# Joined stage of a graph block: causal convolution as diagonal-matrix products on PE, one Silu step for both halves, small chunk items in another order

## The chip, the cores and the metric

The kernel runs on one NeuronCore of a Trainium2 chip. The metric is the device time of one launch in microseconds, the median of several runs. Engines are named as in the profile: PE (TensorE), DVE (VectorE), ACT (ScalarE), POOL (GpSimd), SP (SyncE, which here only issues DMAs).

## The reference, cut to what matters

A graph block of 6250 nodes and 100000 edges: a graph attention, a Mamba layer over the nodes in an order given by their degree, a linear attention, and a mixture of experts behind them. The change lies in the Mamba layer:

```python
def _mamba(xs, in_proj_w, conv_w, conv_b, x_proj_w, dt_proj_w, dt_proj_b, A_log, D_param, out_proj_w):
    xz = xs @ in_proj_w.T
    xc, z = jnp.split(xz, 2, axis=-1)
    K = conv_w.shape[1]                                # 4 taps
    xp = jnp.pad(xc, ((K - 1, 0), (0, 0)))
    xc = sum((xp[k:k + n] * conv_w[:, k] for k in range(K))) + conv_b
    xc = jax.nn.silu(xc)
    dbc = xc @ x_proj_w.T
    dt = jax.nn.softplus(dbc[:, :DT_RANK] @ dt_proj_w.T + dt_proj_b)
    ...
    dA = jnp.exp(dt[:, :, None] * A)
    dBx = (dt * xc)[:, :, None] * Bm[:, None, :]
    # scan over the nodes for 16 states: h = dA*h + dBx, y = h @ C
    y = y + xc * D_param
    y = y * jax.nn.silu(z)
    return y @ out_proj_w.T
```

At the same time the graph attention sums, for each node, `proj[src] * attn` over its edges (a segment sum with a softmax over the edges).

## The kernel before, in words

The program has four stages, one behind the other. The change touches only the second, `stage_both`, which joins two computations so that each fills the other's gaps: the selective scan of Mamba, and the edge sums of the graph attention. On the profile it reaches from about 655 to 2415 us.

**Tiling.** Features lie on partitions (256 features are two halves of 128), nodes along the row: 14 chunks of 448 nodes (`NCH`, `CH`). A chunk is 16 steps, one for each state of the scan, and each step also handles one group of 512 edges. `chunk(g, c, first, final)` is written once for each engine; chunk 0 and chunk 13 are written out, and the 12 between are a loop whose body holds two. No scheduler moves anything: each engine runs its own list in order and waits on semaphores written by hand.

**What every step does.** The names are those of the functions.

- DVE: `weigh` (L1329, the gathered rows by their attention weight), `score_sum`, `drives` (L1264), `leaky`, two halves of `scan` (L1272), `logits` (L1316), `gather_up` (L1337, twice) and `read_out` (L1280). `weigh` of a group waits for its exponential from ACT.
- ACT: two `decays` (L1025, Exp), the one-hot rows of the group three steps ahead (L1050 twice, L1053), `exponential` of the next group (L1069), its share of the weighing (L1080, four), `save` (L1029), and last `bring` (L1062), which copies the one-hot matrix that PE has turned from the PSUM bank `work_ps` to SBUF.
- PE: `sum_rows` (L890), `spread_b` (L814), `add` (L829, and L827 once a chunk), `target_scores` (L853), `turn_one_hot` (L867, into `work_ps`), `spread_c` (L818).
- POOL: the indirect gathers (L746). SP: the loads of indices and targets.

**The small chunk items.** Between these, each step holds at most one item that prepares chunk g+1 or finishes chunk g-1. An item on PE writes the same bank `work_ps` as `turn_one_hot`, so before it PE waits until `bring` of that step has emptied the bank; then ACT, next in its list, waits for the item and copies it out; only then come ACT's decays of the next step. The items before the change, by step:

- 1, 2: `out_rows` (L839) and ACT's `out_row` (L1034) for chunk g-1
- 3, 4: `turn` (L786) and `turned` (L962); 5 to 8: `in_proj` (L795), read by `conv_in` (L974, steps 5 and 6) and `gate` (L983, Silu, steps 7 and 8)
- 6, 7 on DVE: `convolve`, four taps of one half each (L1235, L1238), read by ACT's `conv_out` (L989, Silu with the bias, steps 7 and 8)
- 9: `x_proj` (L803), `split_high` (L995, L998); 10, 11: `dt_proj` (L809), `dt_in` (L1003, L1004)
- 11, 12, 13 on ACT alone: `exp_dt`, `one_dt`, `log_dt` (L1009, L1013, L1017); 14, 15 on DVE: `dt_out` (L1244, L1246, L1251) and `dt_x`; 0 on DVE: `gated` (L1287)

Silu, Ln and Exp lie in different tables of ACT. The profile shows a load (ACT_TABLE_LOAD) before a Silu, an Exp or a Ln that follows one of another kind, and none before Copy, Identity, Abs or Relu.

Ahead of chunk 0 a prologue does the items of chunk 0 one after the other, and then the first one-hot rows.

Of the kernel before, what the change touches and what calls it, by code (L numbers as in the profile page):

```python
# [21 lines left out]
P = 128  # L22
# [492 lines left out]
def stage_both(nc, a, t):  # L515
    with ExitStack() as ctx:
        def two(name, shape, dt=F32):
# [17 lines left out]
        conv = sb(nc, ctx, "m_conv", [P, H2, CH])  # L535
# [109 lines left out]
        def _(sp):  # L645
# [14 lines left out]
            def chunk(g, c, first, final):  # L660
                for s in range(STATES):
# [17 lines left out]
                    if s == 9 and not first:  # L679
                        store(g - 1)  # L680

            def store(g):
                sp.wait_ge(yrow_ok, START + 2 * (g + 1))
                sp.dma_start(t["y"][bass.ds(g * CH, CH), :].rearrange("(j p) f -> p j f", p=TT), yrow[:]).then_inc(y_out, 16)

            chunks(sp, chunk)
            store(NCH - 1)
# [67 lines left out]
        def _(pe):  # L755
# [21 lines left out]
            def turn(g, p, outs=True):  # L777
# [4 lines left out]
                if outs:  # L782
                    pe.wait_ge(yrow_ok, START + 2 * (g - 1))
# [48 lines left out]
            def out_rows(g, p, end=False):  # L832
# [3 lines left out]
                pe.wait_ge(nabs_ok, START + 2 * NCH) if end else pe.wait_ge(nabs_ok, START + 2 * (g + 2))  # L836
# [60 lines left out]
            def chunk(g, c, first, final):  # L897
                for s in range(STATES):
# [1693 lines left out]
```

## Time and profile before

| | us |
|---|---|
| median of 3 runs | 4421.89 |
| lowest, highest | 4419.41, 4428.11 |
| the profiled execution, its own time | 4433.93 |
| its span | 4431.5 |
| stage with the change, first to last step (742 to 2384 us of the span) | 1642 |

Busy time over the span: PE 3367.3 us (76%), DVE 2923.5 (66%), ACT 2080.3 (47%), POOL 1766.0 (40%). The profile comes from one execution that was 12.0 us longer than the median; times of instructions and the sum of the prediction refer to it. In a timeline row the first number is the start in us from the span's start, the second the duration of the row, and a bracket at its end gives how long the engine had been idle before it and what released it.

### The profile page before, as it was taken

How to read it: one execution, taken by the hardware profiler on the slowest of the kernel's cores; microseconds unless marked ns; L12 is line 12 of the kernel's file. 1: busy time of each engine (PE TensorE's matmuls, PEld its weight loads, DVE VectorE, ACT ScalarE, POOL GpSimd, SP SyncE). 2: the span in 40 equal slices, each digit the busy share in tenths (PEclk: the TensorE clock that was granted, in tenths of full speed). 3: DMA queues.
4: the chain of work that ended last, by engine and by line, in shares of the span. 5: the costliest groups of instructions: out<-in, count | busy, mean ns of one | idle time of the engine just before them, and what ended most of it. 6: DMA issues, size and time to landing. Idle time of an engine off the chain costs nothing. (4 is left out here: it accounts for less than half of the span.)

```text
span 4431.5 us, 77111 instructions
## 1 busy us (share of the span) xinstructions
PE 3367.3 (76%) x17592; PEld 2277.3 (51%) x17593; DVE 2923.5 (66%) x5843; ACT 2080.3 (47%) x4324; POOL 1766.0 (40%) x2018
## 2 busy tenths in 40 slices
PE   7887204777777777777774488888888279999998
PEld 5666202454555555554552255555555156666666
DVE  5665824999999999999986466766666223333333
ACT  3232614777887777787772132222322023333333
POOL 0000044766666666666662233434433112222222
PEclk8888556999999999999997798898989689999999
DMA  2121214444444444444566222121211342222221
GB/s 67 61 67 55 90 59 93 116 119 119 120 120 117 120 119 120 120 122 119 124 108 124 68 55 57 43 63 38 67 52 32 133 126 33 33 33 32 33 33 28
DMA packets 383506, 358.70 MB, mean 81 GB/s; under 512 B 169267, under 2 KB 342965, under 8 KB 382948
## 3 DMA queue, kind: packets, MB, share of 16 engines
q1 hardware_dynamic: 297524, 178.07, 15.9%
q0 software_dynamic: 68944, 161.55, 15.3%
q10 hardware_dynamic: 16704, 15.45, 1.3%
q8 instruction: 111, 1.82, 0.2%
q14 instruction: 223, 1.83, 0.1%
HBM read 281.34 MB, written 73.61 MB: 80 GB/s over the span
## 5 line engine op out<-in xcount | busy, mean ns | idle before, releaser
L746 POOL DMA_INDIRECT g_got<-t_table,g_idx x896 | 953.2, 1064 | 285.3 <-issue 267.1
L890 PE MATMUL g_acc_ps<-g_got,g_sel 128*128 128x260 f32 x1792 | 482.8, 417 | 153.1 <-DVE g_got L1329 109.7
L1272 DVE TENSOR_TENSOR_SCAN m_h<-m_decay,m_state,m_drive 128x448 f32<-128x448 f32 x448 | 518.1, 1166 | 7.7 <-issue 1.0
L890 PEld LDWEIGHTS g_acc_ps<-g_got,g_sel 128*128 128x128 f32 x1792 | 360.1, 205 | 256.7 <-issue 195.6
L2355 PE MATMUL e_h_ps<-e_w,e_xT 128*128 x848 | 401.9, 597 | 29.6 <-SPq L2305 29.6
L2378 PE MATMUL e_y_ps<-e_w,e_hT 128*128 x1696 | 383.8, 379 | 0.8 <-DVE e_y L2496 0.8
L829 PE MATMUL m_y_ps<-m_hc,m_ident 128*128 128x448 f32 x896 | 381.5, 548 | 0.0
L2378 PEld LDWEIGHTS e_y_ps<-e_w,e_hT 128*128 128x128 f32 x1696 | 314.1, 190 | 39.6 <-issue 1.4
L1025 ACT ACTIVATE m_decay<-m_dt,m_a_neg 128x448 f32<-128x448 f32 x448 | 273.3, 659 | 37.9 <-DMA g_target<-in_targets 14.7
L199 POOL DMA_INDIRECT t_xs<-r_xrows,r_rank_i x49 | 47.7, 974 | 601.0 <-DVE r_rank_i L489 586.4
L2325 POOL COPY e_at<-e_who 128x1 int32 (+1 forms) x106 | 19.2, 181 | 666.4 <-ACT e_wy L2428 661.8
L1329 DVE TENSOR_TENSOR g_got<-g_got 128x768 f32<-128x768 f32 x224 | 218.4, 975 | 91.1 <-ACT g_got L1069 77.1
L2496 DVE TENSOR_TENSOR e_y<-e_y_ps,e_b 128x256 f32<-128x256 f32 x106 | 45.0, 425 | 318.6 <-PE e_y_ps L2378 318.6
L1264 DVE TENSOR_TENSOR m_drive<-m_u,m_b_ps 128x896 f32<-128x896 f32 x224 | 241.8, 1080 | 7.1 <-issue 7.0
L1280 DVE TENSOR_TENSOR m_hc<-m_h,m_c_ps 128x896 f32<-128x896 f32 x224 | 241.5, 1078 | 0.8
L1080 ACT ACTIVATE g_got<-g_got 128x64 f32<-128x64 f32 x896 | 238.3, 336 | 7.3
L829 PEld LDWEIGHTS m_y_ps<-m_hc,m_ident 128*128 128x128 f32 x896 | 177.1, 198 | 122.7 <-issue 99.8
L2486 DVE TENSOR_TENSOR e_h<-e_h_ps,e_b 128x512 f32<-128x512 f32 x212 | 142.0, 689 | 137.5 <-issue 80.8
L2410 ACT ACTIVATE e_h<-e_h 128x512 f32<-128x512 f32 x212 | 132.8, 626 | 175.1 <-DVE e_h L2486 175.1
L2355 PEld LDWEIGHTS e_h_ps<-e_w,e_xT 128*128 128x128 f32 x848 | 145.9, 192 | 133.6 <-issue 133.5
L1050 ACT ACTIVATE g_away<-g_target,g_slot_minus 128x256 bf16<-128x256 int32 x448 | 200.2, 495 | 0.9 <-DMA g_target<-in_targets 0.9
L1337 DVE TENSOR_TENSOR g_agg<-g_agg,g_acc_ps 128x260 f32 x448 | 184.2, 411 | 14.3 <-PE g_acc_ps L890 11.5
(419 smaller groups left out, 7132.5 us busy)
## 6 DMA issues: line engine op xcount, KB each, us to landing
g_target<-in_targets SPq DMA_DIRECT2D x448, 128.0 KB
e_w<-in_ffn_W SPq DMA_DIRECT2D x16, 1024.0 KB, 9.7
g_got<-t_table,g_idx POOLq DMA_INDIRECT x896
e_rows<-t_xd ACTq DMA_DIRECT2D x106, 130.0 KB, 2.1
g_idx<-in_edges SPq DMA_DIRECT2D x448, 2.0 KB
t_table<-p_tab SPq DMA_DIRECT2D x14, 462.0 KB, 4.5
p_x<-in_xT SPq DMA_DIRECT2D x14, 448.0 KB, 5.1
t_xnT<-p_xn SPq DMA_DIRECT2D x14, 448.0 KB, 2.6
```

Of the source, the lines that this page charges most:

```text
L746: nc.gpsimd.indirect_dma_start(out=got[:, q, m, :], out_offset=None, in_=t["table"], in_offset=bass.IndirectOffsetOnAxis(ap=idx[:, q, m, 0 ...
L829: last = nc.tensor.matmul(y_ps[:, k, 0:CH], ident[:], hc[s % 2][:, k, :], start=(s == 0), stop=(s == STATES - 1))
L890: last = nc.tensor.matmul(acc_ps[:, b, 0:D + HEADS], sel[:, s % 2, b * PAIR + m, :], got[:, q, b * PAIR + m, 0:D + HEADS], start=(m == 0), ...
L1025: nc.scalar.activation(decay[s % 2][:, k, :], dt[c][:, k, :], ACT.Exp, scale=a_neg[:, k, s:s + 1]).then_inc(decay_ok, 1)
L1050: nc.scalar.activation(away[:, s % 2, cols], target[:, s % 2, cols], ACT.Abs, bias=slot_minus[:, bass.ds(quad_no(g, s) * PAIRS + b, 1)]).t ...
L1080: last = nc.scalar.activation(feats, feats, ACT.Identity, scale=got[:, q, BY_DVE, D + h:D + h + 1])
L1264: nc.vector.tensor_tensor(drive[:], u[:], over_halves(b_ps[:, 0:CH]), ALU.mult).then_inc(drive_ok, 1)
L1272: nc.vector.tensor_tensor_scan(h_t[:, k, :], decay[s % 2][:, k, :], drive[:, k, :], state[:, k, s:s + 1], ALU.mult, ALU.add).then_inc(scan ...
L1280: nc.vector.tensor_tensor(hc[s % 2][:], h_t[:], over_halves(c_ps[:, 0:CH]), ALU.mult).then_inc(hc_ok, 1)
L1329: nc.vector.tensor_tensor(feats, feats, got[:, q, 0:BY_DVE, D:D + HEADS].unsqueeze(3).to_broadcast([P, BY_DVE, HEADS, FO]), ALU.mult).then ...
L2355: last = nc.tensor.matmul(h_ps[:, 2 * q + n, :], xT[q][:, k, :], w1[:, e, k * HID + n * 512:k * HID + (n + 1) * 512].rearrange("p e n -> p ...
L2378: last = nc.tensor.matmul(y_ps[:, 0:D], hT[j % 2][:, c, :], w2[:, e, c * D:(c + 1) * D].rearrange("p e n -> p (e n)"), start=(c == 0), sto ...
```

## The change

It does four things, all in `stage_both`.

1. The convolution leaves DVE. PE multiplies the padded row `xpad`, shifted by 0 to 3 nodes, by four diagonal matrices `taps` (128 by 128, made once by DVE) and adds them up in `work_ps`: four f32 products of 448 columns for each half, in steps 7 and 8. ACT copies each out with the bias (Identity).
2. `gate` only copies z. Both Silu of a chunk, of `xc` and of `zs`, run over both halves at once (896 columns), one behind the other, at the end of step 8 (`silus`).
3. The items of chunk g+1 start two steps earlier (turn 1, 2; in_proj 3 to 6; convolution 7, 8), and `out_rows` of chunk g-1 moves from steps 1, 2 to steps 12, 13, ahead of ACT's `one_dt` and `log_dt`.
4. The store of y is issued by ACT in step 14, no more by SP in step 9.

```diff
+            def convolve(g, k):
+                pe.wait_ge(keep_ok, START + g + 1)
+                pe.wait_ge(xz_ok, START + 2 * g + 2)
+                pe.wait_ge(z_ok, START + 2 * g + 2)
+                pe.wait_ge(conv_ok, START + 2 * g + k)
+                for c in range(TAPS):
+                    last = nc.tensor.matmul(work_ps[:, 0:CH], taps[:, k, c, :], xpad[:, k, c:c + CH], start=(c == 0), stop=(c == TAPS - 1))
+                last.then_inc(conv_mm, 1)
...
-                    if 1 <= s <= 11 and there(*after(g, s + 2)):
+                    if 1 <= s <= 13 and there(*after(g, s + 2)):
                         pe.wait_ge(sel_ok, START + quad_no(g, s) + 3)
-                    if s in (1, 2) and not first:
-                        out_rows(g - 1, s - 1)
-                    if s in (3, 4) and not final:
-                        turn(g + 1, s - 3, not first)
                     if not final:
-                        if 5 <= s <= 8:
-                            in_proj(g + 1, s - 5)
+                        if s in (1, 2):
+                            turn(g + 1, s - 1, not first)
+                        if 3 <= s <= 6:
+                            in_proj(g + 1, s - 3)
+                        if s in (7, 8):
+                            convolve(g + 1, s - 7)
...
+                    if s in (12, 13) and not first:
+                        out_rows(g - 1, s - 12, final)
...
-                nc.scalar.activation(zs[c][:, m, :], work_ps[:, 0:CH], ACT.Silu).then_inc(z_ok, 1)
+                nc.scalar.activation(zs[c][:, m, :], work_ps[:, 0:CH], ACT.Copy).then_inc(z_ok, 1)
...
-                nc.scalar.activation(xc[c][:, k, :], conv[:, k, :], ACT.Silu, bias=vecs[:, k, TAPS:TAPS + 1]).then_inc(xc_ok, 1)
+                nc.scalar.activation(xc[c][:, k, :], work_ps[:, 0:CH], ACT.Identity, bias=vecs[:, k, TAPS:TAPS + 1]).then_inc(conv_ok, 1)
+
+            def silus(g, c):
+                act.wait_ge(conv_ok, START + 2 * g + 2)
+                nc.scalar.activation(xc[c][:], xc[c][:], ACT.Silu).then_inc(xc_ok, 1)
+                act.wait_ge(z_ok, START + 2 * g + 2)
+                nc.scalar.activation(zs[c][:], zs[c][:], ACT.Silu).then_inc(zs_ok, 1)
...
+            def store(g):
+                act.wait_ge(yrow_ok, START + 2 * (g + 1))
+                act.dma_start(t["y"][bass.ds(g * CH, CH), :].rearrange("(j p) f -> p j f", p=TT), yrow[:]).then_inc(y_out, 16)
...
-                nc.vector.tensor_scalar(conv[:, k, :], xpad[:, k, 0:CH], vecs[:, k, 0:1], None, ALU.mult).then_inc(tap, 1)
-                for c in range(1, TAPS):
-                    dve.wait_ge(tap, START + 8 * g + 4 * k + c)
-                    nc.vector.scalar_tensor_tensor(conv[:, k, :], xpad[:, k, c:c + CH], vecs[:, k, c:c + 1], conv[:, k, :],
-                                                   ALU.mult, ALU.add).then_inc(tap, 1)
...
+                for c in range(TAPS):
+                    nc.vector.tensor_scalar(taps[:, k, c, :], ident[:], vecs[:, k, c:c + 1], None, ALU.mult).then_inc(skip_ok, 1)
```

How the lists move, at three places. On ACT, from `bring` in step 7 of chunk 0 to the next `bring`, before:

```order
L1062 ACTIVATE g_sel<-m_work_ps 128x512
L983 ACT_TABLE_LOAD
L983 ACTIVATE m_zs<-m_work_ps 128x448
L989 ACTIVATE m_xc<-m_conv,m_vecs 128x448
L1025 ACT_TABLE_LOAD
L1025 ACTIVATE m_decay<-m_dt,m_a_neg 128x448 x2
L1050 ACTIVATE g_away<-g_target,g_slot_minus 128x256 x2
L1053 ACTIVATE g_selT<-g_away,g_ones 128x512
L1069 ACTIVATE g_got<-g_logit,g_shift 128x4x4
L1080 ACTIVATE g_got<-g_got 128x64 x4
L1029 ACTIVATE m_state<-m_h 128x2
L1062 ACTIVATE g_sel<-m_work_ps 128x512
```

The same rows stood in step 8. Now, from `bring` in step 8 (L1078) to the decays of the next step; step 7 has only the bring, the L995 row and the decays:

```order
L1078 ACTIVATE g_sel<-m_work_ps 128x512
L995 ACTIVATE m_xc<-m_work_ps,m_vecs 128x448
L999 ACT_TABLE_LOAD
L999 ACTIVATE m_xc<-m_xc 128x896
L1001 ACTIVATE m_zs<-m_zs 128x896
L1037 ACT_TABLE_LOAD
L1037 ACTIVATE m_decay<-m_dt,m_a_neg 128x448 x2
```

Two table loads of a chunk are gone; the two that stay, both Silu and the copy now stand between one bring and the next decays.

On PE, the item of step 8 of chunk 0 with its neighbours (`turn_one_hot` ahead of it, `spread_c` and `sum_rows` of the next step behind), before:

```order
L867 MATMUL m_work_ps<-g_ident_h,g_selT 128x128 x4
L795 MATMUL m_work_ps<-m_xsT,m_w_in 128x448 x2
L818 MATMUL m_c_ps<-m_parts,m_pick 128x448
L890 MATMUL g_acc_ps<-g_got,g_sel 128x260 x4
L814 MATMUL m_b_ps<-m_parts,m_pick 128x448
```

and now:

```order
L869 MATMUL m_work_ps<-g_ident_h,g_selT 128x128 x4
L798 MATMUL m_work_ps<-m_xpad,m_taps 128x448 x4
L820 MATMUL m_c_ps<-m_parts,m_pick 128x448
L892 MATMUL g_acc_ps<-g_got,g_sel 128x260 x4
L816 MATMUL m_b_ps<-m_parts,m_pick 128x448
```

The item has four products in place of two (the profile counts two instructions for each f32 product).

On ACT, from `bring` in step 13 of chunk 1 to the next decays, before:

```order
L1062 ACTIVATE g_sel<-m_work_ps 128x512
L1017 ACT_TABLE_LOAD
L1017 ACTIVATE m_lg<-m_ex 128x896
L1025 ACT_TABLE_LOAD
L1025 ACTIVATE m_decay<-m_dt,m_a_neg 128x448 x2
```

and now:

```order
L1078 ACTIVATE g_sel<-m_work_ps 128x512
L1044 REGISTER_ALU
L1046 ACTIVATE m_yrow<-m_work_ps 112x512
L1029 ACT_TABLE_LOAD
L1029 ACTIVATE m_lg<-m_ex 128x896
L1037 ACT_TABLE_LOAD
L1037 ACTIVATE m_decay<-m_dt,m_a_neg 128x448 x2
```

The copy of the output rows, with its wait for PE, now stands ahead of the logarithm and its two table loads.

## Rows read from the trace of the kernel before

**Rows 1.** Windows view, the steps of the stage; busy us (instructions) of each engine, granted PE clock.
```profile
742.00:2384.00 1642.00, 1256.05 (x7361) 824.04 (x7362) 1505.32 (x2461) 1269.94 (x3027) 1072.09 (x1157) 0.95 0.49 117
```
**Rows 2.** Waits of DVE from 800 to 2350 us; total us, times, longest.
```profile
DVE g_got L1329 <- ACT g_got L1069: 70.8, 71, 2.5
```
**Rows 3.** Timeline of ACT, chunk 6, step 5: bring, conv_in, decays, next bring.
```profile
1491.56 0.57 ACT L1062 ACTIVATE g_sel<-m_work_ps 128x512 f32<-128x512 f32 x1
...
1494.07 0.54 ACT L974 ACTIVATE m_xpad<-m_work_ps 128x448 f32<-128x448 f32 x1 [1.84 <-PE m_work_ps L795]
1494.51 1.21 ACT L1025 ACTIVATE m_decay<-m_dt,m_a_neg 128x448 f32<-128x448 f32 x2
...
1498.57 0.57 ACT L1062 ACTIVATE g_sel<-m_work_ps 128x512 f32<-128x512 f32 x1
```
**Rows 4.** Timeline of ACT, chunk 6, step 7: bring, conv_out, table load, next bring.
```profile
1505.92 0.57 ACT L1062 ACTIVATE g_sel<-m_work_ps 128x512 f32<-128x512 f32 x1
...
1508.80 0.66 ACT L989 ACTIVATE m_xc<-m_conv,m_vecs 128x448 f32<-128x448 f32 x1
1509.47 1.28 ACT L1025 ACT_TABLE_LOAD   x1
...
1514.84 0.57 ACT L1062 ACTIVATE g_sel<-m_work_ps 128x512 f32<-128x512 f32 x1
```
**Rows 5.** Timeline of DVE, chunk 6: three taps of a half, and weigh of steps 9, 10, 13, 15.
```profile
1497.39 2.12 DVE L1238 SCALAR_TENSOR_TENSOR m_conv<-m_xpad,m_vecs,m_conv 128x448 f32<-128x448 f32 x3
...
1514.12 0.94 DVE L1329 TENSOR_TENSOR g_got<-g_got 128x768 f32<-128x768 f32 x1
...
1522.70 0.96 DVE L1329 TENSOR_TENSOR g_got<-g_got 128x768 f32<-128x768 f32 x1 [2.48 <-ACT g_got L1069]
...
1544.77 0.96 DVE L1329 TENSOR_TENSOR g_got<-g_got 128x768 f32<-128x768 f32 x1 [0.80 <-ACT g_got L1069]
...
1560.35 0.95 DVE L1329 TENSOR_TENSOR g_got<-g_got 128x768 f32<-128x768 f32 x1
```
**Rows 6.** Timeline of ACT, chunk 6: bring of steps 1, 2, 3, 9, 12, 14.
```profile
1465.16 0.60 ACT L1062 ACTIVATE g_sel<-m_work_ps 128x512 f32<-128x512 f32 x1 [1.91 <-PE m_work_ps L867]
...
1472.46 0.57 ACT L1062 ACTIVATE g_sel<-m_work_ps 128x512 f32<-128x512 f32 x1
...
1479.66 0.57 ACT L1062 ACTIVATE g_sel<-m_work_ps 128x512 f32<-128x512 f32 x1
...
1523.77 0.57 ACT L1062 ACTIVATE g_sel<-m_work_ps 128x512 f32<-128x512 f32 x1
...
1545.84 0.58 ACT L1062 ACTIVATE g_sel<-m_work_ps 128x512 f32<-128x512 f32 x1
...
1559.53 0.58 ACT L1062 ACTIVATE g_sel<-m_work_ps 128x512 f32<-128x512 f32 x1
```
**Rows 7.** Timeline of PE, chunk 6: two pairs of f32 products of 448 columns, back to back.
```profile
1519.22 1.67 PE L827 MATMUL m_y_ps<-m_xc,m_skip 128*128 128x448 f32 x4
1520.72 1.67 PE L829 MATMUL m_y_ps<-m_hc,m_ident 128*128 128x448 f32 x4
```
**Rows 8.** Timeline of ACT, chunk 6: PSUM read with a bias, and one of 896 columns.
```profile
1539.73 0.63 ACT L1003 ACTIVATE m_pre<-m_work_ps,m_vecs 128x448 f32<-128x448 f32 x1 [1.11 <-PE m_work_ps L809]
...
1540.92 0.95 ACT L1009 ACTIVATE m_ex<-m_nabs 128x896 f32<-128x896 f32 x1
```
**Rows 9.** Timeline of PE: in_proj in the prologue, in chunk 6, and sum_rows behind a gap.
```profile
714.63 3.32 PE L795 MATMUL m_work_ps<-m_xsT,m_w_in 128*128 128x448 f32 x4 [0.72 <-ACT m_zs L983]
...
1515.47 1.77 PE L795 MATMUL m_work_ps<-m_xsT,m_w_in 128*128 128x448 f32 x4 [2.06 <-ACT g_sel L1062]
...
1561.40 3.69 PE L890 MATMUL g_acc_ps<-g_got,g_sel 128*128 128x260 f32 x8 [4.30 <-DVE g_got L1329]
```
**Rows 10.** Windows view of that last stretch; the granted clock is the third number from the end.
```profile
1560.00:1564.00 4.00, 2.60 (x6) 2.15 (x7) 3.96 (x8) 3.10 (x7) 3.23 (x5) 0.50 0.50 144
```
**Rows 11.** Timeline of POOL, prologue: it waits for the indices of the fourth edge group.
```profile
737.95 0.19 POOL L66 TENSOR_TENSOR g_token<-g_token 128x1 f32<-128x1 f32 x1 [19.57 <-DMA g_idx<-in_edges]
```

More of the change, by code:

```diff
@@ L534, in stage_both @@
         keep = sb(nc, ctx, "m_keep", [P, H2, tail])
-        conv = sb(nc, ctx, "m_conv", [P, H2, CH])
+        taps = sb(nc, ctx, "m_taps", [P, H2, TAPS, P])
         dbc = sb(nc, ctx, "m_dbc", [DBC, CH])
@@ L678, in chunk @@
                         sp.dma_start(rows[:], t["xs"][bass.ds((g + 1) * CH, CH), :].rearrange("(j p) f -> p j f", p=TT)).then_inc(rows_in, 16)
[L679 to L684, printed above, removed]
             chunks(sp, chunk)
-            store(NCH - 1)
             for n in range(7):
@@ L835, in out_rows @@
                 pe.wait_ge(yrow_ok, START + 2 * g + p)
-                pe.wait_ge(nabs_ok, START + 2 * NCH) if end else pe.wait_ge(nabs_ok, START + 2 * (g + 2))
+                pe.wait_ge(nabs_ok, START + 2 * NCH) if end else pe.wait_ge(nabs_ok, START + 2 * (g + 3))
                 for j in range(2):
@@ L932, in _ @@
                 in_proj(0, m)
+            pe.wait_ge(skip_ok, START + 11)
+            for k in range(H2):
+                convolve(0, k)
             x_proj(0, 0)
@@ L965, in carry @@
             def carry(g):
-                act.wait_ge(tap, START + 8 * g)
+                act.wait_ge(conv_mm, START + 2 * g)
                 act.wait_ge(kept, START + g)
@@ L1098, in chunk @@
                     bring(*after(g, s + 2))
-                    if s in (1, 2) and not first:
-                        out_row(g - 1, s - 1)
+                    if s in (12, 13) and not first:
+                        out_row(g - 1, s - 12)
+                    if s == 14 and not first:
+                        store(g - 1)
                     if not final:
+                        if s in (1, 2):
+                            turned(g + 1, s - 1)
+                        if s == 3:
+                            carry(g + 1)
                         if s in (3, 4):
-                            turned(g + 1, s - 3)
-                        if s == 5:
-                            carry(g + 1)
+                            conv_in(g + 1, s - 3)
                         if s in (5, 6):
-                            conv_in(g + 1, s - 5)
+                            gate(g + 1, 1 - c, s - 5, not first)
                         if s in (7, 8):
-                            gate(g + 1, 1 - c, s - 7, not first)
                             conv_out(g + 1, 1 - c, s - 7, not first)
+                        if s == 8:
+                            silus(g + 1, 1 - c)
                         if s == 9:
@@ L1134, in _ @@
                 gate(0, 0, m, False)
+            for m in range(2):
                 conv_out(0, 0, m, False)
+            silus(0, 0)
             split_high(0, 0, False)
@@ L1154, in _ @@
                 out_row(NCH - 1, p)
+            store(NCH - 1)
             act.wait_ge(fin, START + 2)
@@ L1375, in _ @@
                 nc.vector.tensor_scalar(skip[:, k, :], ident[:], vecs[:, k, TAPS + 2:TAPS + 3], None, ALU.mult).then_inc(skip_ok, 1)
+                for c in range(TAPS):
+                    nc.vector.tensor_scalar(taps[:, k, c, :], ident[:], vecs[:, k, c:c + 1], None, ALU.mult).then_inc(skip_ok, 1)
             dve.wait_ge(state0, START + 2)
-            for k in range(H2):
-                convolve(0, k)
             dt_out(0, 0, False)
```

35 lines of the change are left out of this document (14 added, 21 removed).

## The prediction

> **What bounds the kernel now.** I read three views of the stage, in this order. The windows view makes DVE look like the bound: 1505 of 1642 us busy, while ACT and PE are busy for 1270 and 1256 [rows 1]. The waits view is the first warning: within 800 to 2350 us DVE stood still 71 times, 70.8 us in all, and each time for the exponential that ACT owed it [rows 2]. The timeline then shows who sets the pace of which step. I call `bring` of step s B(s) and `weigh` of step s W(s).
>
> Between an item's copy and the next bring ACT is never idle: decays start 1494.51, bring starts 1498.57, so 4.06 us of work that every step has [rows 3]. The other part of a step is a round trip: bring frees the bank, PE does its item, ACT copies it. For an in_proj that is 1491.56 to 1494.51, of which ACT waits 1.84 [rows 3]. ACT can't start the next decays meanwhile, as its list is in order. From B(1) to B(12) of chunk 6 this chain has no slack: 1465.16 to 1545.84, 80.68 us for 11 steps [rows 6]. DVE follows it: W(10) starts 1.07 us ahead of B(9) (1522.70, 1523.77), after 2.48 us of idling, and W(13) starts 1.07 ahead of B(12), after 0.80 [rows 5, 6].
>
> The convolution on DVE is therefore covered. It fills time in steps 6 and 7 in which DVE would have waited for ACT; by W(9) it has just caught up (no bracket), and one step later it idles again [rows 5]. From W(13) to about step 2 of the next chunk DVE is the bound: dt_out, dt_x and gated lie there. W(13) to W(15) takes 15.58 us [rows 5].
>
> So a chunk is ACT's chain from B(1) to B(12) plus DVE's work behind it. What matters is what the change does to the chain.
>
> **The change part by part.**
>
> *Convolution off DVE*: three taps take 2.12 us per half [rows 5]; with the first tap, estimated at 0.5, it is 2.6 a half and 5.2 a chunk. I cost its removal at 0. Its cover is ACT's chain, which gets longer, so the cover stays.
>
> *Turn* in steps 1 and 2 instead of 3 and 4: the two took 1479.66 to 1491.56, 11.90 us [rows 3, 6], and I keep that (it is DVE's pace for two steps, about 5.9 each, so not less).
>
> *in_proj* four times: 7.01 (step 5, with a small copy of the tail), 7.35 (step 6, with another; 1498.57 to 1505.92) and twice about 7.00 for the gates, which are now plain copies: 28.36 us [rows 3, 4].
>
> *Convolution item, step 7*: an in_proj step of 7.00 has two f32 products; two more cost 1.50, the spacing of such pairs [rows 7]. The copy with a bias takes 0.63 instead of 0.54 [rows 3, 8]. 8.59 us.
>
> *Step 8*: the same 8.59, then both Silu before the next decays. A table load and what follows it up to the decays is 1.31 (1509.47 to 1514.84, less 4.06) [rows 4]. Two loads 2.60, two Silu of 896 columns by the nearest row of that size, 0.95 [rows 8], one of them overlapped by 0.08 with the next: 1.84; and 0.10 since the load waits for the end of the copy. 13.13 us. Before, steps 7 and 8 took 1505.92 to 1523.77, 17.85 us [rows 4, 6].
>
> *x_proj and dt_proj*, steps 9 to 11: unchanged, 1523.77 to 1545.84, 22.07 us [rows 6].
>
> New B(1) to B(12): 11.90 + 28.36 + 8.59 + 13.13 + 22.07 = 84.05, against 80.68: **+3.4 us**. In short: two loads less (-2.6), two out_rows steps fewer, but the gates' waits are no more hidden behind a load, and two long items of PE and two long Silu are new on the chain.
>
> *out_rows*, steps 12 and 13: an out_rows step takes 7.20 (1472.46 to 1479.66) [rows 6], that is 4.06, 0.47 for the bring itself, and 2.67 for the round trip. B(12) to B(14) took 13.69 [rows 6] without a round trip; now 13.69 + 2 x 2.67 + 0.1 = 19.1. DVE needed 15.58 for these steps, so here the bound passes to ACT, and W(15) comes at 19.1 behind W(13) instead of 15.58: **+3.5 us**. The logarithm that dt_out needs is also later, but dt_out ends before W(15) even so.
>
> *Store on ACT*: an issue on a queue that has slack in step 14 (DVE's dt holds the next decays). 0; if the issue took a microsecond, the slack still covers it. SP loses a wait that was long fulfilled: 0.
>
> Per chunk that is 6.9 us. In chunks 1 to 12: 12 x 6.9 = 82.8. Chunk 0 has no out_rows, but its ACT was idle in the early steps and now carries items from step 1: between 3.4 and 6.9, I take 6. Chunk 13 has only its out_rows, moved: 0, between -6 and +6 (a stretch with its own waits).
>
> *Prologue*: PE's two convolutions stand between the last in_proj and x_proj, with a Silu behind them. Each takes 0.7 to start [rows 9] and 3.35 until its copy (1.85 for an in_proj, 1.50 more), then come the copy 0.64, the load 1.29, the Silu 0.95 and 0.15 to x_proj: 11.1 us, where 1.2 stood before: about 10 at full clock. The fourth group of indices waits for ACT's first one-hot rows, and POOL idled 19.57 us for it [rows 11], so this delay reaches the first step whole: +10. At the low clock at which the prologue's in_proj ran (3.32 against 1.77 [rows 9]) it would be 16.5.
>
> *PE's clock.* The new step 8 leaves PE with little to do. Counted from B(8), the convolution ends at 3.9 and `sum_rows`, `spread_b` and the two adds at about 9.0; the decays start at 9.1 (13.13 less 4.06), so the next one-hot rows come at 11.9, and x_proj at 13.8. The nearest rows: sum_rows behind 4.30 us of idling ran 3.69 us, four products of 260 columns, where four of 448 take 3.17 (1519.22 to 1522.39) [rows 7]; the granted clock there was 0.50, the 1.2 GHz level [rows 9, 10]. If the same happens, x_proj takes 3.3 instead of 1.77, and ACT waits for it: 13 x 1.5 = 19.5. The two bounds are 0 and 19.5; the gap (4.8 us with 0.6 of work in it) is nearest to the row with 4.30, so I take 19.5. The Trainium skill (TensorE: Matmul & The Clock Gate, "HAM oscillation") has it that a PE that waits between bursts falls back to half clock and begins the next burst slow; by that rule x_proj is slow in every chunk.
>
> **Sum**: 82.8 + 6 + 0 + 10 + 19.5 = 118.3. The profiled execution took 4433.93, so 4552.2; it was 12.0 above the median shown, so the median to expect is **4540 us**.
>
> **One rule against one row.** A load of a table costs the chain 1.31 here [rows 4]: the load itself 1.28, and no pause behind it. The Trainium skill (ScalarE: Activation LUTs, "Table sets: the hidden batching unit") asks to batch activations by set, as this change does, and its section "What ACT_TABLE_LOAD costs" puts a switch at about 2.66 us, with a drain of 1.38 behind the load. This trace doesn't show that drain. By the skill's figure the two switches saved are worth 5.3 us a chunk instead of 2.6, and the sum would be about 36 us lower.
>
> **The rivals.**
>
> *Other side: DVE sets the pace of the whole chunk.* Then the convolution is worth its full time, 14 x 5.2 = 73 us, and the result is 4421.9 - 73 = 4349. For it: DVE's 92% [rows 1]. Against it: the idling at W(10) and W(13) [rows 5]. It would decide if ACT's chain B(1) to B(12) came out at or below 11 steps of DVE, about 5.9 x 11 = 65 us; I have 84. Chance 0.07.
>
> *The clock holds*: everything as forecast, but x_proj at full clock: 4520. For it: the short scores and turns within the gap are work too, and ordinary item steps with 2.06 us of idling ran at full speed (the 1.77 row) [rows 9]. Chance 0.22.
>
> *Table switches dearer than the load*: ACT's pipeline drains at each switch in a way that the two rows don't show, so two fewer give back another 1.37 each a chunk, 13 x 2.74 = 36: 4504. That is the skill's figure. Chance 0.03, as the next decays start 0.02 behind the load.
>
> *Half of the rise vanishes in waits*: ACT also waits where my chain gives it none to lose (out_rows overlapping with something in steps 12 to 14). Without the second term, 12 x 3.5, and without the clock: 4478. Chance 0.07. That the change does not do what it says can be left out: the order shows one load before both Silu and four products in each item.
>
> *No change, or a small gain by shorter chains*: 0.05 together.
>
> My forecast keeps 0.56. **Range**: 4495 to 4570. It holds the forecast, the clock rival and the price of a table; above, 16.5 instead of 10 in the prologue, 6 in chunk 13 and half a microsecond per chunk more. Chances: slower by over 0.2% (9 us, what a measurement of this kernel can tell) 0.88, within it 0.03, faster 0.09.
>
> **What would show each step.** Right: DVE's waits for the exponential grow from 70.8 to some 150 us or more, and DVE's busy time falls by some 70 us with no gain; B(8) to B(9) is about 13.1 us; B(12) to B(14) about 19; W(15) waits for ACT, where it did not before; x_proj takes 3.3 us behind a gap, with 0.50 as granted clock; the first `drives` starts 10 us later. Wrong: a step 8 under 11 us (Silu or loads cheaper than priced), a convolution item that ends later or earlier than 3.3 us, x_proj at 1.77, or a chunk period of 117 us and less, which would mean that the chain isn't where I put it. Before, a chunk took some 117 us; I expect 124 to 126.

## The result, and the profile after

The changed kernel takes 4548.6 us (median of 4 runs, 4539.4 to 4552.7), against 4421.1 for the kernel before: a ratio of 1.0282, with a 95% interval of 1.0263 to 1.0302. The forecast was 4540. The profiled execution took 4539.4 us, its span is 4537.7. That one lies 9.2 us below its median, the one of before 12.8 above its own, so the two traces differ by 105.5 us and the medians by 127.5.

First the windows view again, of the same stretch; it answers to [rows 1].

```profile
742.00:2384.00 1642.00, 1288.52 (x7081) 829.37 (x7082) 1351.82 (x2192) 1187.39 (x2843) 1018.51 (x1092) 0.93 0.44 110
```

DVE had 1505 us of work in these 1642 us and now has 1352, ACT 1187 instead of 1270. Every engine but PE is busy for a smaller share, and the kernel is slower. Nothing here says why; the waits do (800 to 2480 us, the same chunks as [rows 2]; total, times, longest).

```profile
DVE g_got L1343 <- ACT g_got L1085: 138.4, 120, 5.1
...
DVE g_agg L1351 <- PE g_acc_ps L892: 100.8, 79, 2.7
...
ACT m_xc L995 <- PE m_work_ps L798: 90.6, 26, 3.6
...
ACT m_yrow L1046 <- PE m_work_ps L841: 59.2, 25, 3.4
...
ACT m_dbc L1007 <- PE m_work_ps L805: 41.7, 13, 3.4
```

DVE's wait for the exponential has gone from 70.8 to 138.4 us. The second row is another wait of DVE, for PE's row sums. The third is the new wait: ACT stands 3.5 us at each of the 26 convolution items.

The timeline of ACT in chunk 6, from the bring of step 1 to that of step 14, is the chain itself; it answers to [rows 3, 4, 6].

```profile
1515.59 0.60 ACT L1078 ACTIVATE g_sel<-m_work_ps 128x512 f32<-128x512 f32 x1 [0.60 <-PE m_work_ps L869]
...
1555.76 0.57 ACT L1078 ACTIVATE g_sel<-m_work_ps 128x512 f32<-128x512 f32 x1
...
1564.55 0.57 ACT L1078 ACTIVATE g_sel<-m_work_ps 128x512 f32<-128x512 f32 x1
1568.49 0.63 ACT L995 ACTIVATE m_xc<-m_work_ps,m_vecs 128x448 f32<-128x448 f32 x1 [3.37 <-PE m_work_ps L798]
1569.14 1.28 ACT L999 ACT_TABLE_LOAD   x1
1570.44 0.95 ACT L999 ACTIVATE m_xc<-m_xc 128x896 f32<-128x896 f32 x1
1571.29 0.93 ACT L1001 ACTIVATE m_zs<-m_zs 128x896 f32<-128x896 f32 x1
1572.24 1.28 ACT L1037 ACT_TABLE_LOAD   x1
1573.54 1.23 ACT L1037 ACTIVATE m_decay<-m_dt,m_a_neg 128x448 f32<-128x448 f32 x2
...
1577.61 0.58 ACT L1078 ACTIVATE g_sel<-m_work_ps 128x512 f32<-128x512 f32 x1
1581.61 0.54 ACT L1007 ACTIVATE m_dbc<-m_work_ps 112x448 f32<-112x448 f32 x1 [3.42 <-PE m_work_ps L805]
...
1586.53 0.57 ACT L1078 ACTIVATE g_sel<-m_work_ps 128x512 f32<-128x512 f32 x1
...
1601.12 0.57 ACT L1078 ACTIVATE g_sel<-m_work_ps 128x512 f32<-128x512 f32 x1
...
1620.22 0.58 ACT L1078 ACTIVATE g_sel<-m_work_ps 128x512 f32<-128x512 f32 x1
```

The reader is to see: step 7 takes 8.79 us (1555.76 to 1564.55), step 8 13.06 (to 1577.61). In step 8 PE's item ends at 1568.45, and then ACT works alone for 5 us: copy, load, two Silu, load. B(1) to B(12) is 1515.59 to 1601.12, 85.53 us; B(12) to B(14) is 19.10.

PE beside it (x_proj), and the granted clock of that stretch from the windows view:

```profile
1578.24 3.33 PE L805 MATMUL m_work_ps<-m_xc,m_w_dbc 128*112 128x448 f32 x4 [4.12 <-ACT g_sel L1078]
```

```profile
1578.00:1582.00 4.00, 3.76 (x7) 1.82 (x8) 3.06 (x6) 0.58 (x2) 0.00 (x0) 0.57 0.21 46
```

x_proj took 1.76 us before, and now 3.33, mostly at the 1.2 GHz level. On DVE, weigh of steps 13 and 15 of chunk 6, which answer to [rows 5]:

```profile
1600.06 0.96 DVE L1343 TENSOR_TENSOR g_got<-g_got 128x768 f32<-128x768 f32 x1 [0.19 <-ACT g_got L1085]
...
1619.16 0.96 DVE L1343 TENSOR_TENSOR g_got<-g_got 128x768 f32<-128x768 f32 x1 [0.68 <-ACT g_got L1085]
```

19.10 us between them, and W(15) now waits for ACT. The start of chunk 7 shows a wait that I had not foreseen. PE's timeline has the row sums of step 0 and the last add of chunk 6:

```profile
1630.39 4.13 PE L892 MATMUL g_acc_ps<-g_got,g_sel 128*128 128x260 f32 x8 [2.86 <-DVE g_got L1343]
...
1634.70 2.36 PE L831 MATMUL m_y_ps<-m_hc,m_ident 128*128 128x448 f32 x4
```

and DVE's timeline has `gated`:

```profile
1637.28 1.09 DVE L1301 TENSOR_TENSOR m_yg<-m_y_ps,m_zs 128x896 f32<-128x896 f32 x1 [2.18 <-PE m_y_ps L831]
```

`gated` of chunk 6 waits in step 0 for PE's last add. PE is late because its row sums take 4.13 (1.92 in most steps) and its add 2.36. The row sums alone don't tell the difference, as the kernel before has them slow at the same place, behind 4.28 us of idling; what is new is that they start 0.7 us later behind `weigh`, and that the add is slow too:

```profile
1571.79 3.63 PE L890 MATMUL g_acc_ps<-g_got,g_sel 128*128 128x260 f32 x8 [4.28 <-DVE g_got L1329]
...
1575.45 1.67 PE L829 MATMUL m_y_ps<-m_hc,m_ident 128*128 128x448 f32 x4
```

```profile
1577.34 1.09 DVE L1287 TENSOR_TENSOR m_yg<-m_y_ps,m_zs 128x896 f32<-128x896 f32 x1 [0.37 <-PE m_y_ps L829]
```

So this wait has gone from 0.37 to 2.18 us. The loop's body ends between these two chunks.

The two traces and those of the experiments are compared by the mean over chunks 1 to 12 of four pieces of DVE's chain, from the starts of weigh, and of B(1) to B(12):

| us, mean of 12 chunks | W0-W1 | W1-W13 | W13-W15 | W15-W0 | chunk | B1-B12 |
|---|---|---|---|---|---|---|
| before | 7.41 | 86.43 | 15.56 | 8.22 | 117.63 | 81.02 |
| after | 8.58 | 90.59 | 19.65 | 7.96 | 126.79 | 85.67 |
| order_only | 7.67 | 83.93 | 20.88 | 8.06 | 120.54 | 78.75 |
| dve_conv | 7.67 | 84.28 | 20.33 | 8.06 | 120.34 | 79.15 |
| silu_only | 7.36 | 89.81 | 15.82 | 8.31 | 121.30 | 84.28 |
| rows_late | 9.87 | 90.62 | 15.95 | 8.72 | 125.16 | 85.57 |
| fill_gap | 7.68 | 89.15 | 20.15 | 8.00 | 125.00 | 84.03 |
| order_late | 8.13 | 84.32 | 15.90 | 9.69 | 118.04 | 79.38 |
| spread | 8.18 | 82.60 | 16.48 | 8.79 | 116.04 | 77.33 |
| spread_eight | 7.74 | 85.57 | 15.57 | 9.84 | 118.72 | 80.48 |
| spread_fill | 7.62 | 82.94 | 15.63 | 8.42 | 114.61 | 77.59 |

After less before is 9.16 us a chunk, 109.9 in twelve; chunk 0 adds 4.5 (123.6 against 119.1), chunk 13 gives 7.9 back (98.3 against 106.2, first to last weigh), and the stage's first step starts within 0.3 us of where it did. That is, within half a microsecond, the 106.2 us by which the spans differ.

### The profile page after: what moved, and what is told of

Its sections match the earlier page's. It is cut to its first block and busy times, and to the rows that moved or that the text cites. A ratio compares the mean times of both kernels' runs of the same rounds, so it can differ in the third digit from the quotient of the medians.

```text
span 4537.7 us, 77367 instructions
## 1 busy us (share of the span) xinstructions
PE 3479.2 (77%) x17816; PEld 2334.0 (51%) x17817; DVE 2866.0 (63%) x5739; ACT 2070.3 (46%) x4326; POOL 1772.0 (39%) x2018
## 3 DMA queue, kind: packets, MB, share of 16 engines
q8 instruction: 117, 1.92, 0.2%
## 5 line engine op out<-in xcount | busy, mean ns | idle before, releaser
L739 POOL DMA_INDIRECT g_got<-t_table,g_idx x896 | 968.7, 1081 | 289.5 <-issue 275.7
L892 PE MATMUL g_acc_ps<-g_got,g_sel 128*128 128x260 f32 x1792 | 496.1, 425 | 100.2 <-ACT g_got L1096 47.5
L892 PEld LDWEIGHTS g_acc_ps<-g_got,g_sel 128*128 128x128 f32 x1792 | 374.2, 212 | 213.9 <-issue 144.6
```

Of the source, the lines that this page charges most:

```text
L739: nc.gpsimd.indirect_dma_start(out=got[:, q, m, :], out_offset=None, in_=t["table"], in_offset=bass.IndirectOffsetOnAxis(ap=idx[:, q, m, 0 ...
L892: last = nc.tensor.matmul(acc_ps[:, b, 0:D + HEADS], sel[:, s % 2, b * PAIR + m, :], got[:, q, b * PAIR + m, 0:D + HEADS], start=(m == 0), ...
```

## The experiments

Each time is a median, each ratio one against the kernel before, with a 95% interval.

**one_tap** (from the kernel before)

```diff
-                for c in range(1, TAPS):
-                    dve.wait_ge(tap, START + 8 * g + 4 * k + c)
-                    nc.vector.scalar_tensor_tensor(conv[:, k, :], xpad[:, k, c:c + CH], vecs[:, k, c:c + 1], conv[:, k, :],
-                                                   ALU.mult, ALU.add).then_inc(tap, 1)
```

> The kernel before, with DVE's convolution cut to its first tap: three of the four taps are left out, 2.12 us of DVE for each half, 4.2 us a chunk. Theory (the convolution is covered by ACT's chain, so its removal is worth 0): the median stays within 8 us of the kernel before (4413 to 4425), DVE's busy time falls by 14 x 4.2 = 59 us and its waits for the exponential grow by about as much. Rival (DVE sets the pace of the whole chunk): the time falls by those 59 us, to about 4362.

Measured: 4424.8 us, 0.9999 (0.9989 to 1.0008). DVE's busy time over the span falls from 2923.5 to 2874.9, and its wait for the exponential rises from 70.8 to this:

```profile
DVE g_got L1325 <- ACT g_got L1069: 109.2, 95, 2.9
```

The 84 tap instructions that are gone took 57.6 us, near the 59 expected; the busy time, in which overlapping instructions count once, fell by 48.6. So three quarters of the convolution on DVE were free: the work turned into waiting, and the rival "DVE sets the pace" is out.

**order_only** (from the kernel before; the same lines as in the change, without `taps` and `silus`)

```diff
-                        if 5 <= s <= 8:
-                            in_proj(g + 1, s - 5)
+                        if s in (1, 2):
+                            turn(g + 1, s - 1, not first)
+                        if 3 <= s <= 6:
+                            in_proj(g + 1, s - 3)
...
+                    if s in (12, 13) and not first:
+                        out_rows(g - 1, s - 12, final)
...
-                        if s in (6, 7):
-                            convolve(g + 1, s - 6)
+                        if s in (4, 5):
+                            convolve(g + 1, s - 4)
```

> The kernel before with the new order alone: turns in steps 1 and 2, in_proj in 3 to 6, out_rows in 12 and 13, store from ACT; the convolution stays on DVE (steps 4 and 5), Silu is taken for each half as before, now in steps 5 and 6, and steps 7 and 8 hold no item. Theory: B(1) to B(12) loses its two out_rows steps and gains two empty ones, each 4.06 + 0.47 if ACT's, or DVE's 5.9 where DVE is the bound: B(1) to B(12) becomes 76 to 78 us instead of 80.7 (3 to 4.6 less), while W(13) to W(15) grows by 3.5 us. The sum is near zero a chunk: 4421 with 15 to either side. Rival (the new order is what costs most of the 127 us): 4480 or more.

Measured: 4465.3 us, 1.0083 (1.0069 to 1.0097), so 37 us slower, between the two theories. The table has the chain's gain, 2.3 us at B1-B12, but W13-W15 costs 5.3, not 3.5. The reason is on PE (chunk 6, steps 12 and 13):

```profile
1555.64 3.42 PE L832 MATMUL m_work_ps<-m_w_out,m_yg 128*112 128x256 f32 x8 [2.69 <-ACT g_sel L1058]
1565.21 2.77 PE L832 MATMUL m_work_ps<-m_w_out,m_yg 128*112 128x256 f32 x8 [1.74 <-ACT g_sel L1058]
```

In steps 1 and 2 these products took 1.98 us in the kernel before. My 2.67 for the round trip assumed that. Over the 24 items of chunks 1 to 12 they take 20.6 us more than 1.98 each, 1.7 a chunk, and that is what the 5.3 has above the 3.5.

**silu_only** (from the kernel before)

```diff
-                nc.scalar.activation(zs[c][:, m, :], work_ps[:, 0:CH], ACT.Silu).then_inc(z_ok, 1)
+                nc.scalar.activation(zs[c][:, m, :], work_ps[:, 0:CH], ACT.Copy).then_inc(z_ok, 1)
...
+                        if s == 8:
+                            silus(g + 1, 1 - c)
```

> The kernel before with the joined Silu alone: convolution on DVE in steps 6 and 7 and the old order; gate and conv_out copy, and both Silu of 896 columns stand at the end of step 8. Theory: steps 7 and 8 take 19.6 us instead of 17.85 (each gate wait is no more hidden behind a table load; two loads less, two long Silu more), so +1.8 a chunk, and x_proj behind the gap runs at low clock, +1.5: 13 x 3.3 = 43, so 4464, or 4444 if the clock holds. Rival (two table switches less are a gain, as each costs more than its load): 4420 or faster.

Measured: 4481.6 us, 1.0116 (1.0101 to 1.0132), 51 more, where 43 was forecast. Steps 7 and 8 take 7.50 and 12.05 in most chunks (19.55, forecast 19.6), x_proj 3.32, and the chunk 3.67 us more. The prologue, in which both Silu now stand in line, takes 4.5 us more (37.63 against 33.16 from the last turn to the first target scores). Two table switches less a chunk didn't pay for the loss of overlap. On top of order_only, where steps 7 and 8 have no round trip, the same joining costs less: 9 us by the ratios (dve_conv, next), with intervals that overlap. The table has no loss there (120.34 a chunk against 120.54), but the profiled execution of dve_conv lies 10.5 us below its median and that of order_only 2.8. PE's clock is not spared either: behind 2.9 us of idling x_proj takes 1.99 to 3.33 us in 7 of the 13 chunks.

**dve_conv** (from the changed kernel)

```diff
-                        if s in (7, 8):
-                            convolve(g + 1, s - 7)
...
-                nc.scalar.activation(xc[c][:, k, :], work_ps[:, 0:CH], ACT.Identity, bias=vecs[:, k, TAPS:TAPS + 1]).then_inc(conv_ok, 1)
+                nc.scalar.activation(xc[c][:, k, :], conv[:, k, :], ACT.Identity, bias=vecs[:, k, TAPS:TAPS + 1]).then_inc(conv_ok, 1)
...
+                        if s in (4, 5):
+                            convolve(g + 1, s - 4)
```

> The changed kernel with the convolution alone put back on DVE, in steps 4 and 5; conv_out copies with the bias in steps 7 and 8 from SBUF, both Silu stay at the end of step 8, and PE has no item in steps 7 and 8. Theory (PE's convolution costs two round trips of four products on ACT's chain, and DVE's is free): B(7) to B(9) takes 14.8 us instead of 21.7, so 6.4 to 6.9 less a chunk in 12 or 13 chunks: about 4465. Rival (where the convolution runs does not matter, since DVE pays for it or other waits take its place): 4540 to 4550.

Measured: 4471.8 us, 1.0103 (1.0087 to 1.0118): 77 us less than the changed kernel, 83 forecast. B(7) to B(9) is 5.2 + 9.64 = 14.8 us as said.

**one_product** (from the changed kernel)

```diff
-                for c in range(TAPS):
-                    last = nc.tensor.matmul(work_ps[:, 0:CH], taps[:, k, c, :], xpad[:, k, c:c + CH], start=(c == 0), stop=(c == TAPS - 1))
+                for c in range(1):
+                    last = nc.tensor.matmul(work_ps[:, 0:CH], taps[:, k, c, :], xpad[:, k, c:c + CH], start=True, stop=True)
```

> The changed kernel with one product instead of four in each of PE's two convolution items: three of the four taps are left out, the item, its waits and its copy stay. Theory (an item costs the chain its round trip plus the length of its products, 0.75 us each): B(7) to B(8) falls from 8.80 to about 6.5 and B(8) to B(9) from 13.06 to 10.8, 4.5 us a chunk in 13 chunks and 5 to 9 in the prologue: 64 to 67 less, about 4483. The rest of what the convolution on PE costs against the convolution on DVE (75 measured) is then the two bare round trips, which DVE's pace partly hides. Rival (the round trip itself is what costs, the products are short beside it): above 4520.

Measured: 4489.5 us, 1.0144 (1.0129 to 1.0160), 59 less than the changed kernel. B(7) to B(8) is 6.54, B(8) to B(9) 10.81. So the length of the six products that are gone from ACT's chain is three quarters of what PE's convolution costs over DVE's; the other 18 us are left for the two round trips with one product each.

**rows_late** (from the changed kernel)

```diff
-                    if s in (12, 13) and not first:
-                        out_rows(g - 1, s - 12, final)
+                    if s in (14, 15) and not first:
+                        if final:
+                            pe.wait_ge(sel_ok, START + QUADS)
+                        out_rows(g - 1, s - 14, final)
```

> The changed kernel with out_rows and out_row moved from steps 12 and 13 to steps 14 and 15, the store from step 14 to 15. Theory (in steps 12 and 13 the two round trips come on top of one_dt, log_dt and two table loads, so ACT's steps become longer than DVE's; in 14 and 15, where DVE also has dt_out and dt_x, they fit beside them): B(12) to B(14) goes back from 19.1 to 13.7 us, W(13) to W(15) from 19.1 to 15.6, so 4 to 5 us less in 12 chunks: about 4498 (4485 to 4510). Rival (the waits only move two steps on, W(15) to W(1) grows by as much): about 4548.

Measured: 4535.4 us, 1.0250 (1.0236 to 1.0265), 13 less than the changed kernel, 50 forecast: my theory's first half holds (W13-W15 15.95), its second does not. W0-W1 and W15-W0 take 2.1 us of the 3.7 back. Out_rows in step 14 runs slow behind PE's idling, in step 15 not (chunk 7):

```profile
1744.30 3.61 PE L841 MATMUL m_work_ps<-m_w_out,m_yg 128*112 128x256 f32 x8 [4.79 <-ACT g_sel L1080]
1753.22 1.98 PE L841 MATMUL m_work_ps<-m_w_out,m_yg 128*112 128x256 f32 x8 [1.13 <-ACT g_sel L1080]
```

**fill_gap** (from the changed kernel)

```diff
+                    if s == 9 and not final:
+                        pe.wait_ge(conv_ok, START + 2 * (g + 1) + 2)
+                        for _ in range(4):
+                            nc.tensor.matmul(work_ps[:, 0:CH], ident[:], w_in[:, 0, 0:CH], start=True, stop=True)
```

> The changed kernel with added work: PE computes four f32 products of 448 columns in step 9 of each chunk, between the add and the target scores, whose result nobody reads, so that it is not idle while ACT does both Silu. Theory (x_proj runs at the 1.2 GHz level because of the gap before it): x_proj takes 1.77 us instead of 2.4 to 3.3, B(9) to B(10) goes from 8.9 to 7.5, and the time falls by up to 20 us, to about 4528. Rival (the granted clock does not follow PE's own work, or the added products hold up the target scores and turn as much as they save): 4548 or slower.

Measured: 4525.6 us, 1.0230 (1.0217 to 1.0243): 23 us less, with more work. One x_proj:

```profile
837.91 1.76 PE L805 MATMUL m_work_ps<-m_xc,m_w_dbc 128*112 128x448 f32 x4 [1.11 <-ACT g_sel L1082]
```

All are at 1.76 but the prologue's, B(9) to B(10) is 7.35 in every chunk, and the stretch from 1566 to 1582 us has 1.00 as granted clock. B1-B12 falls by 1.64. So the slow x_proj comes from PE's idling in step 8. Not all of the 23 us is x_proj's: W0-W1 falls by 0.90 a chunk too, and W13-W15 rises by 0.50, as more of the out_rows products are slow.

**order_late** (from order_only; out_rows as in rows_late)

```diff
-                    if s in (12, 13) and not first:
-                        out_rows(g - 1, s - 12, final)
+                    if s in (14, 15) and not first:
...
+                        out_rows(g - 1, s - 14, final)
```

> The kernel with the new order alone (convolution on DVE in steps 4 and 5, Silu for each half in 5 and 6), but with out_rows in steps 14 and 15 instead of 12 and 13, and the store in step 15. Theory (the whole cost of the new order lies in out_rows' new place): the order alone measured 4465; B(12) to B(14) goes from 20 to 22 us back to 13.7 and W(13) to W(15) from about 20.5 to 15.6, B(1) to B(12) stays at 78.2 against 80.7 before. That is 4.9 x 12 = 59 less: about 4406, and so some 2.4 x 12 = 29 less than before at best, if steps 14 to 0 hide the round trips. Rival (round trips in steps 14 and 15 cost as much as in 12 and 13): 4465.

Measured: 4427.9 us, 1.0009 (1.0000 to 1.0018), 33 less than order_only by the ratios, 59 forecast. W13-W15 gives back 5.0 and W15-W1 takes 2.1. The new order's cost lies in out_rows' place, but 14 and 15 aren't free either. The slow item is again the one of step 14 (chunk 5):

```profile
1442.51 3.75 PE L832 MATMUL m_work_ps<-m_w_out,m_yg 128*112 128x256 f32 x8 [4.20 <-ACT g_sel L1060]
1452.14 1.98 PE L832 MATMUL m_work_ps<-m_w_out,m_yg 128*112 128x256 f32 x8 [0.69 <-ACT g_sel L1060]
```

**spread**, a version built from the readings (from order_late)

```diff
-                        if 3 <= s <= 6:
-                            in_proj(g + 1, s - 3)
+                        if s in (3, 4, 5, 7):
+                            in_proj(g + 1, min(s - 3, 3))
...
+            def silus(g, c, ahead=True):
+                act.wait_ge(z_ok, START + 2 * g + 1)
+                nc.scalar.activation(zs[c][:, 0, :], zs[c][:, 0, :], ACT.Silu).then_inc(zs_ok, 1)
+                for k in range(H2):
+                    conv_out(g, c, k, ahead)
...
-                        if s in (4, 5):
-                            convolve(g + 1, s - 4)
+                        if s in (5, 7):
+                            convolve(g + 1, (s - 5) // 2)
```

> A version built from the readings: convolution on DVE (steps 5 and 7), turns in steps 1 and 2, in_proj in 3, 4, 5 and 7, the first gate a plain copy, one table load in step 7 hidden behind PE's item and then all four Silu of 448 columns behind it, x_proj in 9, dt_proj in 10 and 11, out_rows in 14 and 15. Steps 6 and 8 hold no item. Theory: B(1) to B(12) takes about 74.4 us instead of 80.7 before, one table switch instead of two, and steps 12 to 0 cost what they did: 6.3 x 13 = 82 less than 4422, about 4345 (4320 to 4400, since round trips in 14 and 15 and DVE's two steps with four taps may each take back 2 us a chunk). Rival (DVE, then at 92% or more in these steps, becomes the bound, or out_rows in 14 and 15 holds up the next chunk): 4400 to 4440.

Measured: 4402.2 us, 0.9946 (0.9933 to 0.9959): faster than both kernels, by 21 us over before, but 57 short of my number and inside the rival's band. It changes several things at once, and its parts were not tried one by one. B1-B12 is 77.3, not 74.4: step 8 takes 6.0 to 7.9 us without an item, as DVE, with the second half of the convolution in step 7, is the bound there (it idles less than 0.1 us a chunk from W(8) to W(10), while ACT waits). And out_rows in 14 and 15 costs W0-W1 and W13-W15 0.8 and 0.9 more.

**spread_eight** (from spread)

```diff
-                    if s in (14, 15) and not first:
+                    if s in (8, 14) and not first:
...
-                        out_rows(g - 1, s - 14, final)
+                        out_rows(g - 1, (s - 8) // 6, final)
```

> The version spread with out_rows of the first half moved from step 14 to the free step 8, that of the second half from step 15 to 14 and the store to 14, so that step 15, next to the loop's end, holds no round trip. Theory: W(15) to W(0) and W(0) to W(1) go back to 8.2 and 7.4 us (8.8 and 8.2 in spread), W(13) to W(15) from 16.5 to about 16, and step 8 takes 7.2 instead of 6.2 to 7.7: some 1 us a chunk less than spread, about 4390 (4380 to 4402). Rival (the round trip in step 8 pushes x_proj and the chain behind it by its whole 2.7 us): 4415 or more.

Measured: 4438.0 us, 1.0034 (1.0022 to 1.0046), where 4390 was forecast. The theory fell. W0-W1 and W13-W15 go down as said, but B1-B12 rises by 3.15 and W15-W0 by 1.05, though DVE was the bound in step 8. Now out_rows is slow in both places (chunk 6, steps 8 and 14):

```profile
1509.47 3.50 PE L832 MATMUL m_work_ps<-m_w_out,m_yg 128*112 128x256 f32 x8 [2.02 <-ACT g_sel L1066]
1555.11 3.76 PE L832 MATMUL m_work_ps<-m_w_out,m_yg 128*112 128x256 f32 x8 [4.02 <-ACT g_sel L1066]
```

**spread_fill** (from spread; a second pair of such products goes into `work_ps` ahead of the target scores)

```diff
+                    if s == 14 and not first and not final:
+                        pe.wait_ge(hc_ok, START + quad_no(g, s + 1))
+                        for _ in range(2):
+                            nc.tensor.matmul(c_ps[:, 0:CH], ident[:], w_in[:, 0, 0:CH], start=True, stop=True)
```

> The version spread with added work in step 14 of 12 chunks: PE computes two f32 products of 448 columns before the target scores and two between the turn and out_rows, whose results nobody reads. In spread, out_rows of step 14 takes 3.75 us at the 1.2 GHz level in most chunks and 1.98 in step 15; in spread_eight it took about 3.7 in both its places (8 and 14). Theory (the moved out_rows cost what they do because PE is idle before them): out_rows in step 14 takes 1.98 us, B(14) to B(15) falls from 9 us to about 8, 1 to 1.8 us less in 12 chunks: about 4385 (4378 to 4392). Rival (the clock does not come back for four products, or they hold up the scores, the turn and out_rows by as much as they save): 4402 or more.

Measured: 4392.9 us, 0.9943 (0.9927 to 0.9958), just above the 4378 to 4392 that was expected. Steps 14 and 15 of chunk 6:

```profile
1534.70 1.98 PE L832 MATMUL m_work_ps<-m_w_out,m_yg 128*112 128x256 f32 x8 [1.14 <-ACT g_sel L1074]
1541.90 1.98 PE L832 MATMUL m_work_ps<-m_w_out,m_yg 128*112 128x256 f32 x8 [1.05 <-ACT g_sel L1074]
```

Out_rows of step 14 takes 1.98 in every chunk, B(14) to B(15) 7.3, and the table has 1.43 us less a chunk than spread. That the slow products come from PE's idling is shown by that. Whether the whole kernel is faster than spread is open: the ratios are 0.9943 and 0.9946, and the table compares the fastest of six executions with the slowest of five.

## Why the prediction held, and which of its steps did not

By the ratios, the change falls into three steps: the new order +37 us, the joined Silu on top of it +9 (the two intervals overlap a little), the convolution on PE on top of both +79. The forecast's terms, one by one:

- **Convolution off DVE: 0.** Shown by one_tap for three of the four taps. DVE's busy time fell by 57.5 (about 70 forecast), without a gain, and its wait for the exponential rose to 138.4, short of the 150 that I had named.
- **B(1) to B(12)**: 84.05 plus 1.5 of slow x_proj forecast, 85.53 in chunk 6, 85.67 in the mean. Step 8 was put at 13.13 (its two Silu come to 1.82 by the terms given there, not 1.84) and is 13.06, in every chunk; step 7 at 8.59 and is 8.80 in most. fill_gap, dve_conv and one_product each took away one part of this and found its price.
- **PE's clock: 19.5.** x_proj takes 17.6 us more than 1.76 each over the 13 chunks, and fill_gap got 23 us back. The rival "the clock holds" fell. The row that decided (4.30 us of idling, then the low level) did so rightly: x_proj's gap is 4.12. Its make-up was not as I had it, since the scores and the turn run right ahead of the gap (1573.44 to 1574.12) and not within it. By the rule of the Trainium skill (TensorE: Matmul & The Clock Gate, "HAM oscillation") x_proj is slow in every chunk; the trace agrees, with 2.37 to 3.33 us in all 13, where the kernel before has 1.76.
- **out_rows in 12 and 13: +3.5 us a chunk.** Right in kind (W(15) waits for ACT), but a little too small: 4.09 in the mean. The step that failed is the round trip of 2.67, which took the products at full clock. That held in chunk 6 (19.10 from B(12) to B(14)), but in 7 of the 24 items of chunks 1 to 12 they run slow (up to 3.29), which is 0.5 us a chunk; in order_only 17 of 24 do.
- **A term that was missing**: W0-W1 grew by 1.17 us, as `gated` waited 2.0 to 3.0 us for PE's add at the start of chunks 3, 5, 7, 9 and 11, where it had waited 0 to 0.5. The granted clock there (1630 to 1634 us) is 0.50. I had looked for PE's clock behind one gap only. So a chunk takes 126.8 us, above my 124 to 126.
- **Chunk 0: +6** (and 1.5 for x_proj), 4.5 measured. **Chunk 13: 0**, -7.9 measured, just outside the 6 that I allowed. Some 2.5 of it lie in the steps behind 1 and 2, which hold no out_rows any more; the cause of the rest wasn't tested. In the experiments that chunk takes from 98.0 to 105.2 us, and in one_tap, which changes nothing in it, 102.6 against 106.2.
- **Prologue: +10**, and the first `drives` 10 us later. In the trace the first `drives` starts 0.3 us earlier instead. From the last turn to the first target scores it took 33.16 us before and 38.57 after, so 5.4 more; the other 5.4 came back because the stage before it ended sooner in this execution. These rows say why it wasn't 10:

```profile
697.04 3.35 PE L788 MATMUL m_work_ps<-m_xsT,m_w_in 128*128 128x448 f32 x4 [0.63 <-ACT m_xsT L968]
701.12 1.74 PE L788 MATMUL m_work_ps<-m_xsT,m_w_in 128*128 128x448 f32 x4 [0.73 <-ACT m_xpad L980]
```

Three of the four in_proj ran at full clock here (1.74 us), where they took 3.32 before [rows 9]; that is 3 x 1.58 = 4.7. In rows_late and fill_gap, whose prologue is the same, four and three are slow, and the stretch takes 45.4 and 44.3, 12.2 and 11.2 more than before. So the term was of about the right size, and the profiled execution met the clock early. This is also the likely reason why the medians differ by more than the traces (argued, not shown).
- **The store on ACT: 0.** Not tried alone; an issue takes ACT's queue 0.33 us.
- **The table rule.** The price of a table switch was put at the load itself. Step 8 at 13.06 against 13.13 speaks for it: the decays start 0.02 us behind the load. silu_only has two switches less a chunk and cost 51 us. The Trainium skill (ScalarE: Activation LUTs, "What ACT_TABLE_LOAD costs") puts a switch at about 2.66 us, the load and a drain; no row here shows that drain, as the load itself starts 0.02 us behind the copy.

So the mechanism was right, but that the total came out so near is in part luck. Against the sum of 118.3, the per-chunk terms were some 0.8 us too small (+9 us in all), and chunk 0, chunk 13 and the trace's prologue lay 3, 8 and 10 below; these misses partly cancel, and the two spans differ by 106.2. The medians differ by 127.5, so the median lies 9 us above the 4540.

## What to carry to other kernels

When two engines hand one PSUM bank to and fro in list order, a unit of work isn't priced by its engine's share but by whether its round trip stands on the chain: of the convolution's 5.2 us of DVE a chunk, the 4.2 that one_tap took away were free, and the same convolution on PE cost 79 us in all. Price each step from bring to bring (a few rows of a timeline), and find where the pace passes from one engine to the other. A round trip costs less where the other engine is the bound, but don't take it as free: out_rows' two made W13-W15 5.3 us longer in steps 12 and 13 (order_only), moving them to 14 and 15 took only 2.5 us off the chunk (order_late), and one of them in step 8, where DVE was the bound, cost 3.15 on the chain (spread_eight). And look at what ran on PE just before an item: a moved item can take twice as long in its new place, though nothing in the code says so.

## What the runs showed of the hardware

- The same four f32 products of out_rows (x8 in the rows) took 1.98 us in steps 1 and 2, and up to 3.76 in steps 8, 12, 13 and 14, behind 1.7 to 6.2 us of PE's idling. The last gap alone doesn't tell: the changed kernel has them at 1.98 behind 2.69 us of idling and at 2.78 behind 1.98 in two steps of one chunk (chunk 4, below), and x_proj at 2.37 and at 3.33 behind the same 4.1. Four added f32 products around the turn brought 1.98 back in step 14.

```profile
1347.03 1.98 PE L841 MATMUL m_work_ps<-m_w_out,m_yg 128*112 128x256 f32 x8 [2.69 <-ACT g_sel L1078]
...
1355.16 2.78 PE L841 MATMUL m_work_ps<-m_w_out,m_yg 128*112 128x256 f32 x8 [1.98 <-ACT g_sel L1078]
```

- Useless work on PE can make a kernel faster: 13 x 4 products gave 23 us.
- Joining activations to save table loads can cost more than it saves: in silu_only two loads of 1.28 us less a chunk and 3.3 us more on the chain, about half of it by PE's clock in x_proj.
- Around the end of the loop's body the trace puts idle time down to "issue" (at the start of chunk 7, 2.23 us on DVE and 2.96 on ACT in the changed kernel, 3.11 and 3.03 in the one before), that is, to nothing that the profile shows.
